# Router and expert columns inside the second layer's product, and a gate by tanh

## The diff under test

The high and low parts of M get 36 more columns in their first half, and layer 1's products run in two halves, of 292 and 256 columns, in two banks; `z_logits`, `z_rows` and the two folding helpers go. The softmax is done block by block between the halves of later blocks, in the order 0, 1, 2, 4, 3, 5, 6, 7. Both halves are added to x1 as soon as they end, and the expert product goes to the second bank by itself and is added afterwards; for the last block it is two halves. The gate is 0.5 tanh(y/2) + 0.5, in place of silu(y)/y with a guard for small y. The first two banks of M are kept until `m_high` and `m_low` have read them. The fifth weight sum of `w_down` moves from ScalarE to VectorE, some sums, maxima and evacuations change their place, block 4 of x is quantised earlier, and the hidden row's evacuation is one instruction.

```diff
+M_KEPT = 2
...
+Y_ORDER = (0, 1, 2, 4, 3, 5, 6, 7)
+HALF_H = H // 2
+HALF_Z = HALF_H + ZL
...
-        bank_y = [bank[i] for i in (4, 5, 6, 7, 2, 0, 4, 5, 6)]
+        bank_y = [(bank[i], bank[i + 1]) for i in (4, 6, 0, 2, 4, 6, 0, 2)]
...
-        m_h = sb("m_h", [P, KH, H], F32R)
-        m_l = sb("m_l", [P, KH, H], F32R)
-
-        m_s = sb("m_s", [P, KH, 2 * ZL], F32R)
-        ms_h, ms_l = m_s[:, :, 0:ZL], m_s[:, :, ZL:2 * ZL]
+        m_h = sb("m_h", [P, KH, 2, HALF_Z], F32R)
+        m_l = sb("m_l", [P, KH, 2, HALF_Z], F32R)
+        ms_h, ms_l = m_h[:, :, 0, HALF_H:HALF_Z], m_l[:, :, 0, HALF_H:HALF_Z]
...
             def conv_out(g):
                 b0, b1 = GROUPS[g]
                 act.wait_ge(conv_ps, g + 1)
-                act.activation(ycond[:, b0:b1], bank_conv[g][:, 0:b1 - b0], ACT.Copy).then_inc(ycond_done, 1)
-
-            def gate_silu(g):
...
-                act.activation(ysilu[:, b0:b1], ysafe[:, b0:b1], ACT.Silu).then_inc(ysilu_done, 1)
+                act.activation(ytanh[:, b0:b1], bank_conv[g][:, 0:b1 - b0], ACT.Tanh, scale=0.5).then_inc(ycond_done, 1)
 
             def m_copy(k):
                 act.wait_ge(fold_ps, k + 1)
-                if k == 0:
+                if k == M_KEPT:
                     act.wait_ge(tern_out, 2 * NC - 1)
                 act.activation(m_full[:, k, :], bank_m[k][:], ACT.Copy).then_inc(mfull_done, 1)
 
             def m_high(k):
-                act.wait_ge(mfull_done, k + 1)
-                act.activation(m_h[:, k, :], m_full[:, k, :], ACT.Copy).then_inc(mh_done, 1)
+                if k < M_KEPT:
+                    act.wait_ge(fold_ps, k + 1)
+                else:
+                    act.wait_ge(mfull_done, k + 1 - M_KEPT)
+                act.activation(m_h[:, k, :, 0:HALF_H], m_rows(k).rearrange("p (s c) -> p s c", s=2),
+                               ACT.Copy).then_inc(mh_done, 1)
 
...
@@ -645,8 +629,7 @@
                     act.wait_ge(ht_landed, 16 * (b + 1))
                     if b >= 2:
                         act.wait_ge(down_ps, b - 1)
-                    act.activation(h_t[0:FL, b % 2, KW, :], ht_i[0:FL, KW, :], ACT.Copy).then_inc(ht_done, 1)
-                    act.activation(h_t[:, b % 2, 0:KW, :], ht_i[:, 0:KW, :], ACT.Copy).then_inc(ht_done, 1)
+                    act.activation(h_t[:, b % 2, :, :], ht_i, ACT.Copy).then_inc(ht_done, 1)
...
                 if b == 0:
-                    for k in range(KH):
+                    for k in range(M_KEPT, KH):
                         m_copy(k)
...
+                    weight_sum_down(2)
                     weight_sum_down(3)
-                    weight_sum_down(4)
...
+            def exponentials(b):
+                i = Y_ORDER.index(b)
+                act.wait_ge(lmax_done, i + 1)
+                act.activation(ex[:, b, :], lg[:, b, :], ACT.Exp, bias=lmax[:, b:b + 1],
+                               accum_out=esum[:, b:b + 1]).then_inc(ex_done, 1)
+
+            def zt_out(b):
+                act.wait_ge(zt_ps, Y_ORDER.index(b) + 1)
+                act.activation(zt[:, b, :], bank_y[b][0][0:ZS, HALF_Z:HALF_Z + P], ACT.Copy).then_inc(zt_done, 1)
+
+            x1_high(5)
+            exponentials(0)
+            hidden_evacuate(7)
+            zt_out(0)
...
-            def last_columns(dst, high, low):
...
-            def z_logits(half):
-
-                b0 = 4 * half
-                pe.wait_ge(x1l_done, b0 + 4)
+            def layer1(b, half):
+
...
-            def z_rows():
...
+                    if b < 2:
+                        n = chunk_no(NB - 1, b + 1)
+                        pe.wait_ge(silu_done, n + 1)
+                        pe.wait_ge(hmul_done, n + 1)
+                    elif b == 2:
+                        pe.wait_ge(ht_done, ht_copies(NB - 1))
+                    elif b == 3:
+                        pe.wait_ge(x1_done, NB)
+                        pe.wait_ge(x1l_done, NB)
+                    else:
+                        pe.wait_ge(res_done, Y_ORDER.index(b - 4) + 1)
+                    pe.wait_ge(x1l_done, b + 1)
+                    if b == 0:
+                        pe.wait_ge(ml_done, KH)
+                w = HALF_H if half else HALF_Z
+                dst = bank_y[b][half][:, 0:w]
                 n = 0
                 for k in range(KH):
                     for a, m in ((x1t_h, m_h), (x1t_h, m_l), (x1t_l, m_h)):
-                        pe.matmul(bank_y[n_res][:, h0:h1], a[:, b, k, :], m[:, k, h0:h1], start=(n == 0), stop=False)
+                        mm = pe.matmul(dst, a[:, b, k, :], m[:, k, half, 0:w], start=(n == 0), stop=(n == 3 * KH - 1))
                         n += 1
-
-            def experts(n_res):
-                b, h0, h1 = RESULTS[n_res]
-                pe.wait_ge(zt_done, b // 4 + 1)
+                mm.then_inc(y_ps[half], 1)
+
+            def weighted_transpose(b):
+                pe.wait_ge(zs_done, Y_ORDER.index(b) + 1)
+                if b == Y_ORDER[0]:
+                    pe.wait_ge(ones_done, 1)
+                pe.transpose(bank_y[b][0][0:ZS, HALF_Z:HALF_Z + P], zstack[:, b, :], ident[:]).then_inc(zt_ps, 1)
+
+            def experts(b):
+                pe.wait_ge(zt_done, Y_ORDER.index(b) + 1)
                 pe.wait_ge(b_done, 1)
-                pe.matmul(bank_y[n_res][:, h0:h1], zt[:, b, :], b_stack[:, h0:h1], start=False,
-                          stop=True).then_inc(y_ps, 1)
+                pe.wait_ge(y_added[1], Y_ORDER.index(b) + 1)
+                if b != Y_ORDER[-1]:
+                    pe.matmul(bank_y[b][1][:], zt[:, b, :], b_stack[:], start=True, stop=True).then_inc(experts_ps, 1)
+                    return
+                pe.wait_ge(y_added[0], NB)
+                for half in range(2):
+                    pe.matmul(bank_y[b][1 - half][:, 0:HALF_H], zt[:, b, :],
+                              b_stack[:, half * HALF_H:(half + 1) * HALF_H],
+                              start=True, stop=True).then_inc(experts_ps, 1)
...
@@ -1018,30 +1002,44 @@
 
 
             last = NB - 1
-            layer1(0)
+            layer1(0, 0)
+            layer1(0, 1)
             x1_transposes(last - 2)
             down(last - 1)
             hidden_transposes(last)
-            layer1(1)
+            layer1(1, 0)
+            weighted_transpose(0)
+            layer1(1, 1)
+            experts(0)
             x1_transposes(last - 1)
             down(last)
-            layer1(2)
+            layer1(2, 0)
+            weighted_transpose(1)
+            layer1(2, 1)
+            experts(1)
             x1_transposes(last)
-            z_logits(0)
-            z_logits(1)
-            layer1(3)
-            z_rows()
-            layer1(4)
-            layer1(5)
-            pe.wait_ge(zs_done, 1)
-            for b in range(NB):
-                mm = pe.transpose(bank_zs[b // 4][0:ZS, (b % 4) * P:(b % 4 + 1) * P], zstack[:, b, :], ident[:])
-                if b % 4 == 3:
-                    mm.then_inc(zt_ps, 1)
-            for n in range(len(RESULTS)):
-                if n >= 6:
-                    layer1(n)
-                experts(n)
+            layer1(4, 0)
+            weighted_transpose(2)
+            layer1(4, 1)
+            experts(2)
+            layer1(3, 0)
+            weighted_transpose(4)
+            layer1(3, 1)
+            experts(4)
+            layer1(5, 0)
+            weighted_transpose(3)
+            layer1(5, 1)
+            experts(3)
+            layer1(6, 0)
+            weighted_transpose(5)
+            layer1(7, 0)
+            experts(5)
+            layer1(6, 1)
+            weighted_transpose(6)
+            layer1(7, 1)
+            weighted_transpose(7)
+            experts(6)
+            experts(7)
...
-            def y_safe(g):
+            def gates(g):
 
                 o = slice(*GROUPS[g])
                 dve.wait_ge(ycond_done, g + 1)
-                link(dve.tensor_tensor(ytiny[:, o], ycond[:, o], ycond[:, o], ALU.mult))
...
+                link(dve.tensor_scalar(gate[:, o], ytanh[:, o], 0.5, 0.5, ALU.mult, ALU.add))
...
@@ -1264,8 +1247,8 @@
 
             def m_low(k):
                 dve.wait_ge(mh_done, k + 1)
-                dve.tensor_tensor(m_l[:, k, :], m_full[:, k, :], m_h[:, k, :].bitcast(F32),
-                                  ALU.subtract).then_inc(ml_done, 1)
+                dve.tensor_tensor(m_l[:, k, :, 0:HALF_H], m_rows(k).rearrange("p (s c) -> p s c", s=2),
+                                  m_h[:, k, :, 0:HALF_H].bitcast(F32), ALU.subtract).then_inc(ml_done, 1)
...
+
+            def weight_sum_down(i):
+                j0, n, rows = DOWN_PARTS[i]
+                dve.wait_ge(ld_down[i], 16)
+                dve.tensor_reduce(wsum[0:rows, 2, i:i + 1], raw_down[0:rows, j0:j0 + n, :].rearrange("p j h -> p (j h)"),
+                                  AX.X, ALU.add, apply_absolute_value=True).then_inc(dsum_dve_done, 1)
...
                 if b == 1:
+                    weight_sum_down(4)
+                    selection_out()
```

(201 more changed lines are left out.)

121 lines of the change are left out of this document (16 added, 105 removed).

## The program it belongs to

```python
# layer 0
y = jnp.einsum('bet,bt->be', x, mask) / denom
yc = lax.conv_general_dilated(y[:, None, :], conv_w, window_strides=(1,), padding=[(PAD, PAD)], ...)[:, 0, :]
x * jax.nn.sigmoid(yc)[:, :, None]
...
gate = jax.nn.silu(_bitlinear(x, w_gate))      # w_gate, w_up: 1376 x 512
up = _bitlinear(x, w_up)
_bitlinear(gate * up, w_down)                  # w_down: 512 x 1376, row-quantised gate * up
...
# layer 1, on c = x @ w_eff.T
y = jnp.einsum('bth,oh->bto', c, W_base) + b_base
z = jnp.einsum('bth,erh->bter', c, A)          # four active experts, rank 8: 32 columns
contribs = jnp.einsum('bter,eor->bteo', z, Bm) * SCALING
logits = (jnp.einsum('bth,eh->bte', c, router_W) + router_b)[..., active]   # 4 columns
alpha = jax.nn.softmax(jnp.log(prior + EPS) + logits / GAMMA, axis=-1)
y + jnp.einsum('bteo,bte->bto', contribs, alpha)
...
x = x + layer0(x)
x = x + layer1(x)
```

## Where the time went without the edit

| what | value |
|---|---|
| time, median of 3 runs | 151.74 us (151.52 to 152.86) |
| the profiled execution | 151.12 us, span 149.3 us |
| TensorE busy | 134.9 us (90%) |
| VectorE busy | 110.4 us (74%) |
| ScalarE busy | 97.6 us (65%) |
| L971, products of layer 1 with `m_h` and `m_l`, 128x512 | 72 and 36 times, 377 and 369 ns |
| L881 and L887, gate and up products | 96 times each, 367 ns |
| L918, down products | 83 times of 128 rows, 379 ns |
| L667, ScalarE, `fr` from a bank, 128x512 | 8 times, 594 ns |
| L1406, VectorE, result added to x1 | 9 times, 625 ns |

### One profiled run, no edit

One profiled execution on the slowest core, in us unless ns is written; L12 is line 12 of the kernel. 1 busy time (PEld: TensorE's weight loads), 2 busy tenths in 40 slices (PEclk: granted clock), 3 DMA queues, 4 the chain that ended last, 5 costly groups with the idle time before them and its releaser, 6 DMA issues.

```text
span 149.3 us, 2158 instructions
## 1 busy us (share of the span) xinstructions
PE 134.9 (90%) x638; PEld 81.3 (54%) x643; DVE 110.4 (74%) x288; ACT 97.6 (65%) x160; POOL 11.0 (7%) x30
## 2 busy tenths in 40 slices
PE   6779999997799649979998989999999999999993
PEld 2255666652354225536544444555576776787792
DVE  2899899999996996999989928999994122044661
ACT  3799999996898989964377389997653307100200
POOL 7100000000000044100005200000000000000000
PEclk9999999999999999998699999999999999999999
DMA  4999999639800231712501916050500000000193
GB/s 159 341 405 420 423 413 405 235 90 386 305 0 0 49 62 27 118 38 31 97 0 27 109 35 132 2 97 0 97 7 0 0 0 0 0 4 0 74 379 109
DMA packets 20151, 18.95 MB, mean 127 GB/s; under 512 B 14150, under 2 KB 14534, under 8 KB 20140
## 3 DMA queue, kind: packets, MB, share of 16 engines
q1 hardware_dynamic: 20140, 18.82, 40.7%
HBM read 13.54 MB, written 2.10 MB: 105 GB/s over the span
## 4 chain that ended last, share of the span: by engine, by line
PE 47%; issue 28%; DVE 12%; DMA 5%; POOL 3%; ACT 2%; SPq 0%; POOLq 0%; ACTq 0%; DVEq 0%
PE bank L971 15%; PE bank L918 8%; PE bank L881 4%; PE bank L887 4%; DMA raw_gate<-raw_gate 3%; PE bank L791 3%; PE bank L792 3%; POOL head_sb L476 3%; PE bank L802 2%; DMA head_sb<-in_head 2%; DVE masks L1112 2%; PE bank L929 1%; PE bank L978 1%; DVE cond L1100 1%; PE bank L863 1%
## 5 line engine op out<-in xcount | busy, mean ns | idle before, releaser
L881 PE MATMUL bank<-tern_g,head_sb 128*128 128x464 bf16 (+1 forms) x96 | 23.4, 367 | 2.7 <-ACT wbt L633 1.2
L887 PE MATMUL bank<-tern_u,head_sb 128*128 128x464 bf16 (+1 forms) x96 | 23.3, 367 | 0.6 <-DVE raw_gate L1293 0.6
L971 PE MATMUL bank<-m_h,fr 128*128 128x512 f32 (+1 forms) x72 | 22.2, 377 | 0.0
L918 PE MATMUL bank<-tern_d,delta 128*128 128x512 bf16 (+1 forms) x83 | 19.6, 379 | 1.4 <-DVE tern_d L1187 1.1
L1293 DVE TENSOR_TENSOR raw_gate<-bank,wbt 128x464 f32<-128x464 f32 (+1 forms) x24 | 15.1, 631 | 4.0 <-ACT wbt L633 3.5
L633 ACT ACTIVATE wbt<-bank,s_g 128x464 f32<-128x464 f32 (+1 forms) x24 | 14.8, 633 | 2.3 <-PE bank L881 2.3
L881 PEld LDWEIGHTS bank<-tern_g,head_sb 128*128 128x128 bf16 x96 | 9.1, 103 | 11.5 <-ACT wbt L633 1.6
L887 PEld LDWEIGHTS bank<-tern_u,head_sb 128*128 128x128 bf16 x96 | 9.4, 100 | 10.8 <-DVE raw_gate L1293 1.6
L802 PE MATMUL bank<-wbt,cond 128*128 128x512 f32 x32 | 14.8, 599 | 0.0
L971 PEld LDWEIGHTS bank<-m_h,fr 128*128 128x128 f32 x72 | 13.1, 188 | 2.7
L918 PEld LDWEIGHTS bank<-tern_d,delta 128*128 128x128 bf16 (+1 forms) x88 | 8.6, 98 | 11.0 <-DVE tern_d L1187 1.6
(11 more groups left out here) (165 smaller groups left out, 222.8 us busy)
## 6 DMA issues: line engine op xcount, KB each, us to landing
raw_gate<-in_w_gate_t SPq DMA_DIRECT2D x4, 688.0 KB, 8.9
raw_up<-in_w_up_t SPq DMA_DIRECT2D x4, 688.0 KB, 14.2
xs<-in_x SPq DMA_DIRECT2D x8, 256.0 KB, 13.8
out_x<-xs SPq DMA_DIRECT2D x7, 256.0 KB, 2.2
raw_down<-in_w_down_t SPq DMA_DIRECT2D x2, 768.0 KB, 5.5
cond<-in_cond_w SPq DMA_DIRECT2D x4, 256.0 KB, 6.1
wbt<-in_w_base_t SPq DMA_DIRECT2D x4, 256.0 KB, 10.7
raw_down<-in_w_down_t SPq DMA_DIRECT2D x2, 512.0 KB, 7.7
```

The lines of the kernel that those rows point to most:

```text
L881: mm = pe.matmul(bank_g[n % 2][:, 0:w], xq_t[:, b % 2, k, :], tern_g[:, k, f0:f0 + w], start=(k == 0), stop=(k == KH - 1))
L887: mm = pe.matmul(bank_u[n % 2][:, 0:w], xq_t[:, b % 2, k, :], tern_u[:, k, f0:f0 + w], start=(k == 0), stop=(k == KH - 1))
L918: mm = pe.matmul(bank_down[:], h_t[0:rows, b % 2, j, :], tern_d[0:rows, j, :], start=(j == 0), stop=(j == KF - 1))
L971: pe.matmul(bank_y[n_res][:, h0:h1], a[:, b, k, :], m[:, k, h0:h1], start=(n == 0), stop=False)
```

## Measured

Change in run time: -2.7%.

| | before | after |
|---|---|---|
| time, median | 151.93 us (4 runs) | 147.39 us (4 runs, 147.20 to 148.28) |
| ratio after to before, 95% interval | | 0.9726 [0.9672, 0.978] |
| span of the profiled execution | 149.3 us | 145.5 us |
| TensorE, VectorE, ScalarE busy | 134.9, 110.4, 97.6 us | 130.7, 119.4, 98.1 us |

The kernel is 4.5 us faster, 2.7%. On a third chip, over five rounds, the same two kernels took 151.97 and 146.78 us, ratio 0.9658 [0.9605, 0.9711]. One of the six executions of after there, the profiled one of 148.83 us, is counted as a slow one by its time; without it the median is 146.36 us.

A forecast was written before the change was run, and what follows sets the result against it. The prediction took TensorE to set the pace from about 60 us to the last matrix product. Its terms, -3.8 in that stretch, +1.3 at the end and -1.3 before 60 us, summed to -3.8 us: 147.9 us, range 145.7 to 150.4.

The forecast's parts named there:

- 3.8 us off TensorE's work in layer 1: Layer 1 to the last product: 3.7 and 1.7 us of router products and transposition removed, 1.6 us of columns added.
- 1.3 us more at the end: After the last layer-2 product: additions and expert halves take some 1.9 us with waits, 1.3 us lost.
- 1.3 us less ahead of layer 1: Before 60 us: ScalarE loses two bank copies, one weight sum and two gate waits, partly met by weight waits; 1.3 us gained.
- The way to the other side: Softmax in eight round trips no longer hides: 5.8 us given back, 153.7 us; chance of slower by over 1%: 0.07.

## Afterwards

### Why the prediction was right

The forecast was 147.9 us, 3.8 us less, from three terms: 3.8 us off TensorE's work in layer 1, 1.3 us more at the end, 1.3 us less ahead of layer 1. The time was 147.39 us, and the profiled span fell by 3.8 us. In the profile the three terms came to -4.5, +3.2 and -2.5 us. The first held for the work itself; the two others missed by 1.9 and 1.2 us in opposite directions, and that the sum came out as well as it did is luck.

- **The main cause: work left the stretch in which TensorE sets the pace.** The forecast took the 3.7 us of router products and the 1.7 us of their transposition off the end whole, and charged 1.6 us for 36 more columns. Between the first and the last layer-1 product the profile shows 37.8 us before and 33.3 after, a gain of 4.5; the columns cost 0.2 us a block, as forecast (1.62 us for twelve products of 292 columns, 1.42 for 256). About 0.4 us of the 4.5 (an estimate from the chains of waits) is only work moved behind the last product, and 0.3 are a wait for ScalarE that is gone, which leaves the 3.8 of the forecast. With sixteen products of 512 columns put back into this stretch it took 36.9 us in place of 33.3, and the kernel 151.3 us (the median without its two slowest runs) in place of 147.4: such work costs its full duration there. With the layer-1 part of the change alone the time fell from 152.69 to 150.83 us on one chip.
- **The way to the other side did not occur.** It was that a softmax split into eight round trips would show, with 0.6 us a block. TensorE is busy for 33.20 of 33.20 us in this stretch. Each block's results have the next block's products to hide behind, and VectorE, which has 24.27 us of work there, is the one that waits (4.2 us for TensorE's logits).
- **The end was mis-sized.** The forecast was 1.3 us longer, and the profile shows 3.2 (3.0 to 6.2 us). The chain of additions and expert products is as forecast: from the start of the last layer-1 product to the end of the last addition it is 0.86 us before and 2.15 after, 1.3 more. What the sum left out is the store: 2.1 us before, from the end of the last addition to the end of the span, and 4.0 after. An instruction packet that takes 1.3 us of one of the sixteen DMA engines starts in the middle of the last stores, and their last share, moved at about a sixteenth of the rate, lands 1.5 us behind the rest. With TensorE's instruction stream moved on by 27 products the packet came some 4 us earlier, and the store took 2.4 us. Three profiles with the packet in the last stores have an end of 6.2, 6.2 and 6.8 us, three without it 4.6 us each. The time did not follow: on one chip the kernel with the moved stream took 146.81 us, the kernel after 146.78 (146.36 without its slowest run). In both profiles of the moved stream the stretch ahead of layer 1 was 1.4 us or more longer than in the first profile of after, for each profile has a spell of 3.4 us in which TensorE's granted clock is at half speed (1.2 GHz), and with the moved stream it came near 73 us, in after near 53. Up to the fourth block's gate products the first profiles of the two go alike (60.76 us in both). Why the spell came later stays open, as does what the executions without a profile did.
- **The part ahead of layer 1 was undersized, and by how much is open.** The forecast was 1.3 us; two copies of a bank and the gate's round trips are gone, and one sum moves from ScalarE to VectorE. With this part alone the time fell by 2.7 us, from 152.69 to 149.95 (1.5 to 3.4 us by the interval). In its profile layer 1 began 1.0 us earlier than before, in that of after 2.5. The difference is where the spell at half clock fell: between 51 and 58 us, where TensorE waits anyway, it cost nothing, and between 71 and 78 us 1.7 us. Why the medians differ by 2.7 and the profile by 1.0 us is not settled; the executions of one kernel differ in their mean granted clock (0.977 to 0.988 with this part alone, 0.966 to 0.989 before), and where their spells lie isn't on record.
- **A new wait that the forecast did not name** gives part of this back: the third convolution stands in TensorE's queue for 2.3 us until VectorE has read the bank that it now shares with the first residual. In the profile with the layer-1 part alone, which keeps the old banks, it does not wait: after is 3.3 us ahead of that profile at the gate products before it (67.55 against 70.89 us) and 0.8 us at those behind it (71.82 against 72.60). What it costs in the kernel's time was not tried.

### What to carry to other kernels

A product whose result is needed later anyway can ride as extra columns on a product with the same stationary operand: here 36 columns cost 1.6 us in all by the rows of the chain, against 5.4 us for products of their own and their transposition. That pays in full only where the engine is busy without a gap, which the windows show in one row. Count the end from the last product to the end of the span, store included, and not only to the last addition.

### What the runs showed of the hardware

The granted clock of TensorE fell to half for a spell in each profile, at places that differ between kernels: near 53 us in both profiles of after, near 73 us in both of the kernel with its stream moved on. A spell of about the same length cost nothing in the first place, where TensorE waited anyway, and 1.7 us near 73 us. That is as much as a term of this sum, so two profiles are compared stretch by stretch, with the granted clock beside each, before a difference of 1 or 2 us is given to a change.

An instruction packet is counted on the same sixteen DMA engines as the data. One that took 1.3 us of one of them held the last store back by 1.6 us when it fell into it (4.0 against 2.4 us); whether the earlier ones cost anything stays open. Before had five such packets and none near the end; after, with 57 more products in its trace, had six, and the sixth came 1 us after TensorE's last one.
